# Second attention of a gated two-layer kernel: scores from halves of the rows, maxima of a pair added by one product

**Trace summary.** The page is one execution under the profiler, slowest core; times in us unless marked ns, Lnnn a source line. Parts: engine busy times, 40 slices in busy tenths (PEclk is TensorE's granted clock), DMA queues, the critical chain, the costliest instruction groups (busy, mean ns, idle before and its releaser), DMA issues. The chain is left out here.

```text
span 1001.4 us, 18177 instructions
## 1 busy us (share of the span) xinstructions
PE 831.4 (83%) x6485; PEld 615.7 (61%) x6500; DVE 725.2 (72%) x1338; ACT 596.1 (60%) x1143; POOL 171.6 (17%) x165
## 2 busy tenths in 40 slices
PE   1468999999999971999995899999999999559940
PEld 0256766766766750555552777787787887448830
DVE  6567777777777777799986577777777776464468
ACT  0975788788788764888884365465555556422210
POOL 5024243243243230000001110010010010000006
PEclk9879999999999985999998799999999999779975
DMA  8600000000000001400000000000000230000004
GB/s 307 222 11 12 22 12 12 21 10 10 21 10 11 2 1 46 84 1 0 0 1 10 22 11 23 11 10 21 11 10 10 49 75 1 1 1 0 0 1 168
DMA packets 20142, 31.42 MB, mean 31 GB/s; under 512 B 5185, under 2 KB 6337, under 8 KB 20097
## 3 DMA queue, kind: packets, MB, share of 16 engines
q1 hardware_dynamic: 19600, 30.76, 10.3%
q10 hardware_dynamic: 336, 0.07, 0.0%
q0 software_dynamic: 160, 0.00, 0.0%
HBM read 26.63 MB, written 4.19 MB: 31 GB/s over the span
## 5 line engine op out<-in xcount | busy, mean ns | idle before, releaser
L678 DVE TENSOR_REDUCE a_nmax<-a_pM 128x8 fp32r<-128x384 f32 x128 | 70.3, 549 | 72.2 <-PE a_pM L501 69.9
L480 POOL TENSOR_TENSOR a_VM<-a_vT,ones 32x544 f32<-32x544 f32 x64 | 87.2, 1362 | 179.0 <-DVE a_vT L717 175.4
L499 PE MATMUL a_pM<-a_KM,a_QD 128*128 128x192 f32 x512 | 114.5, 346 | 1.9 <-PEq L89 1.1
L524 PEld LDWEIGHTS a_pY<-a_ET,a_VM 128*64 128x64 f32 x2176 | 74.1, 141 | 47.7 <-issue 37.5
L499 PEld LDWEIGHTS a_pM<-a_KM,a_QD 128*128 128x128 f32 x512 | 82.5, 190 | 15.6 <-issue 9.0
L575 ACT ACTIVATE a_E<-a_pM 128x384 f32<-128x384 f32 x128 | 62.8, 491 | 43.7 <-PE a_pM L508 42.7
L524 PE MATMUL a_pY<-a_ET,a_VM 128*64 128x48 f32 (+2 forms) x2176 | 87.0, 228 | 0.6 <-ACT a_yraw L600 0.6
L1178 PE MATMUL a_pE<-a_QT,a_KB 128*128 128x256 f32 x256 | 82.2, 403 | 0.5 <-DVE a_nmaxT L1367 0.5
L686 DVE STREAM_TRANSPOSE a_ET<-a_E 128x1024 f32<-128x1024 f32 x64 | 78.2, 1224 | 0.0
L1371 DVE RECIPROCAL a_rec<-a_den 128x512 f32<-128x512 f32 x16 | 53.6, 3353 | 32.9 <-ACT a_den L1300 32.9
L1164 POOL TENSOR_TENSOR x<-x,a_gbo 128x512 f32 (+1 forms) x16 | 25.0, 1564 | 249.9 <-DVE a_xn L1343 247.4
(11 more groups left out here) (301 smaller groups left out, 1905.2 us busy)
## 6 DMA issues: line engine op xcount, KB each, us to landing
a_ctx<-in_ctx SPq DMA_DIRECT2D x32, 256.0 KB
x<-in_x SPq DMA_DIRECT2D x4, 1024.0 KB, 9.4
out<-x SPq DMA_DIRECT2D x16, 256.0 KB, 2.0
w_raw_down<-in_L_ffn_w_down SPq DMA_DIRECT2D x4, 688.0 KB, 14.1
w_raw_gate<-in_L_ffn_w_gate SPq DMA_DIRECT2D x1, 2560.0 KB, 18.9
w_raw_up<-in_L_ffn_w_up SPq DMA_DIRECT2D x1, 2560.0 KB, 17.4
f_codes<-in_L_ffn_codes SPq DMA_DIRECT2D x4, 512.0 KB, 8.5
a_wq_in<-in_L_xattn_Wq SPq DMA_DIRECT2D x1, 1024.0 KB, 5.7
```

What stands on the lines that cost most here:

```text
L480: pool.tensor_tensor(VM[rows, a, :, :, 0, n, :], vT[rows, :, :, :], ones, ALU.mult).then_inc(spread, 1)
L499: pe.matmul(p[:, i, :, :], QD[:, a, t, :, :].rearrange("p n t -> p (n t)"), KM[:, a, :, TB * t:TB * t + W0], start=(i == 0), stop=False, s ...
L524: mm = pe.matmul(pY[a][r // 2][rows, lo:hi], VM[:, a, j, r, :, :, :].rearrange("p e n d -> p (e n d)"), ET[:, r, at:at + hi - lo], start=( ...
L678: dve.tensor_reduce(nmax[:, m, :], pM[m % NBM][:, :, :, :].rearrange("p i r c -> p (i r) c"), AX.X, ALU.max, negate=True).then_inc(maxed, 1)
```

**Starting point.**

- median of 3 (range): 1000.86 us (999.68 to 1002.88)
- the profiled execution: time, span: 1003.16 us, 1001.4 us
- busy over the span: PE, PEld, DVE, ACT, POOL: 831.4, 615.7, 725.2, 596.1, 171.6 us
- 740 to 760 us, second attention: PE, DVE, ACT busy of 20 us: 19.60, 14.45, 11.26 us
- granted TensorE clock there: 1.00
- one tile (starts of two reciprocals, 740.68 and 759.79): 19.11 us

**Task.**

```python
Q = Q.reshape(B, S, NUM_KV, GROUPS, HEAD_DIM).transpose(0, 2, 3, 1, 4)
K = K.reshape(B, S, NUM_KV, HEAD_DIM).transpose(0, 2, 1, 3)
V = V.reshape(B, S, NUM_KV, HEAD_DIM).transpose(0, 2, 1, 3)
scores = jnp.einsum('bhgqd,bhkd->bhgqk', Q, K) * scale
w = jax.nn.softmax(scores, axis=-1)
y = jnp.einsum('bhgqk,bhkd->bhgqd', w, V)
x = x + jnp.tanh(g_xattn[1]) * (y.transpose(0, 3, 1, 2, 4).reshape(B, S, EMBED) @ Wo + bo)
```

**Modification.** Before, each of four calls of `scores` made two head pairs for one bank: a float32 product over all 128 rows and two products of 128 columns with `sel`, one for each pair of query groups. Now each of two calls makes four head pairs for both banks, in turn; each product reads only the 64 rows that hold its keys, and the maxima of a pair are added by one product of 256 columns. `nmax` is therefore transposed in two parts, and `nmaxT` holds the 16 rows of maxima twice, from partitions 0 and 64. The query projection is split in two, around the second call, and the exponential for the last bank goes ahead of the query copies.

```diff
--- before.py
+++ after.py
@@ -1114,9 +1114,9 @@
 
         VB = sb("VB", [P, 2, BPT, KP, 2, 2, HD])
         E = sb("E", [P, 2, 2, G * S])
-        nmax = sb("nmax", [P, BPT, 2, NKV])
-        nmaxT = sb("nmaxT", [P, P], F32R)
-        sel = sb("sel", [P, BPT, 2, KP, P], F32R)
+        nmax = sb("nmax", [P, 2, BPT, NKV])
+        nmaxT = sb("nmaxT", [P, G, S], F32R)
+        sel = sb("sel", [P, BPT, KP, P], F32R)
 
         den, rec, yraw = (sb(n, [P, BPT, G, S]) for n in ("den", "rec", "yraw"))
 
@@ -1168,20 +1168,22 @@
         def _(pe):
             pe.wait_ge(w_in.loaded, w_in.loads)
 
-            def scores(t, a, b, kh):
-
-                n = 4 * t + 2 * b + kh
+            def scores(t, a, b):
                 if not (isinstance(t, int) and t == 0 and b == 0):
-                    pe.wait_ge(exped, n - 1)
+                    pe.wait_ge(exped, 4 * t + 2 * b)
                 for j in range(2):
-                    kp = 2 * kh + j
-                    pe.matmul(pE[kh][:, j, :], KB[:, a, b, kp, :, :].rearrange("p e s -> p (e s)"),
-                              QT[:, a, b, :, :].rearrange("p g s -> p (g s)"), start=True, stop=False,
-                              skip_group_check=True)
-                    for gp in range(2):
-                        mm = pe.matmul(pE[kh][:, j, gp * 2 * S:(gp + 1) * 2 * S], sel[:, b, gp, kp, :], nmaxT[:, :],
-                                       start=False, stop=(gp == 1), skip_group_check=True)
-                mm.then_inc(keyed, 1)
+                    for kh in range(2):
+                        rows = slice(64 * kh, 64 * kh + 64)
+                        pe.matmul(pE[kh][:, j, :], KB[rows, a, b, 2 * kh + j, :, :].rearrange("p e s -> p (e s)"),
+                                  QT[rows, a, b, :, :].rearrange("p g s -> p (g s)"), start=(j == 0), stop=False,
+                                  skip_group_check=True)
+                for j in range(2):
+                    for kh in range(2):
+                        rows = slice(64 * kh, 64 * kh + 64)
+                        mm = pe.matmul(pE[kh][:, j, :], sel[rows, b, 2 * kh + j, :], nmaxT[rows, :, :].rearrange("p g s -> p (g s)"),
+                                       start=False, stop=True, skip_group_check=True)
+                        if j == 1:
+                            mm.then_inc(keyed, 1)
 
             def weigh(t, a, b, kh):
                 n = 4 * t + 2 * b + kh
@@ -1193,6 +1195,12 @@
                                    VB[:, a, b, 2 * kh + j, :, :, :].rearrange("p o e n -> p (o e n)"),
                                    E[:, kh, j, :], start=True, stop=True, skip_group_check=True)
                 mm.then_inc(weighed, 1)
+
+            def project_q(gs):
+                for g in gs:
+                    for k in range(KD):
+                        mm = pe.matmul(pX[:, g, :], wq[:, k, g, :], xT[:, k, :], start=(k == 0), stop=(k == KD - 1))
+                return mm
 
             def row_scores(it, b, gp):
                 pe.matmul(pM[gp][:, :, :].rearrange("p a b -> p (a b)"), QR[:, b, 2 * gp:2 * gp + 2, :].rearrange("p g s -> p (g s)"),
@@ -1218,10 +1226,12 @@
                     mm.then_inc(turned, 1)
                 if live(-1):
                     if not past(-1, 1):
-                        pe.wait_ge(vector_set, 2)
+                        pe.wait_ge(vector_set, 5)
                     pe.wait_ge(maxed, 4 * it)
-                    pe.transpose(pM[0][0:32, 0:2, :].rearrange("p a b -> p (a b)"), nmax[:, :, :, :].rearrange("p b g h -> p (b g h)"),
-                                 sh.ident[:, :]).then_inc(max_turned, 1)
+                    for gp in range(2):
+                        mm = pe.transpose(pM[0][0:BPT * NKV, 2 * gp:2 * gp + 2, :].rearrange("p a b -> p (a b)"),
+                                          nmax[:, gp, :, :].rearrange("p b h -> p (b h)"), sh.ident[:, :])
+                    mm.then_inc(max_turned, 1)
                 if live(0):
                     pe.wait_ge(cT_copied, it + 1)
                     for k in range(KD):
@@ -1231,21 +1241,19 @@
                     mm.then_inc(kv_done, 1)
                 if live(-1):
                     pe.wait_ge(max_copied, it)
-                    scores(it - 1, o, 0, 0)
-                    scores(it - 1, o, 0, 1)
-                    weigh(it - 1, o, 0, 0)
-                    scores(it - 1, o, 1, 0)
-                    weigh(it - 1, o, 0, 1)
+                    scores(it - 1, o, 0)
                 if live(0):
                     pe.wait_ge(xT_copied, it + 1)
                     if not past(0, 1):
                         pe.wait_ge(wq_sorted, KD)
-                    for g in range(G):
-                        for k in range(KD):
-                            mm = pe.matmul(pX[:, g, :], wq[:, k, g, :], xT[:, k, :], start=(k == 0), stop=(k == KD - 1))
-                    mm.then_inc(q_done, 1)
-                if live(-1):
-                    scores(it - 1, o, 1, 1)
+                    project_q((0, 1))
+                if live(-1):
+                    weigh(it - 1, o, 0, 0)
+                    weigh(it - 1, o, 0, 1)
+                    scores(it - 1, o, 1)
+                if live(0):
+                    project_q((2, 3)).then_inc(q_done, 1)
+                if live(-1):
                     weigh(it - 1, o, 1, 0)
                 if live(-2):
                     if not past(-2, 1):
@@ -1321,6 +1329,7 @@
                     act.activation(yh[:, :, :, :], yT[:, :, :, :], ACT.Copy).then_inc(y_high, 1)
                 if live(-1):
                     exp(it - 1, 1, 0)
+                    exp(it - 1, 1, 1)
                 if live(0):
                     act.wait_ge(q_done, it + 1)
                     for g in range(G):
@@ -1329,7 +1338,6 @@
                     if not past(0, 1):
                         act.activation(woh[:, :, :], wo[:, :, :], ACT.Copy).then_inc(wo_high, 1)
                 if live(-1):
-                    exp(it - 1, 1, 1)
                     if past(-1, 1):
                         act.wait_ge(normed, it - 1)
                     copy_y(it - 1, 0)
@@ -1346,11 +1354,13 @@
             normalize(0, 0)
 
 
-            rows = BPT * 2 * NKV
-            dve.tensor_copy(sel[:, :, :, :, :].rearrange("p b g k (e s) -> p (b g k e) s", e=2),
-                            sh.ident[:, 0:rows].rearrange("p (n a) -> p n a", a=1).broadcast_to([P, rows, S])).then_inc(vector_set, 1)
-            dve.memset(nmaxT[:, :].bitcast(F32), 0.0).then_inc(vector_set, 1)
-            dve.wait_ge(vector_set, 2)
+            for kh in range(2):
+                for b in range(BPT):
+                    at = 64 * kh + NKV * b + 4 * kh
+                    dve.tensor_copy(sel[:, b, 2 * kh:2 * kh + 2, :].rearrange("p k (e s) -> p (k e) s", e=2),
+                                    sh.ident[:, at:at + 4].rearrange("p (n a) -> p n a", a=1).broadcast_to([P, 4, S])).then_inc(vector_set, 1)
+            dve.memset(nmaxT[:, :, :].rearrange("p g s -> p (g s)").bitcast(F32), 0.0).then_inc(vector_set, 1)
+            dve.wait_ge(vector_set, 5)
             dve.wait_ge(zeroed, 2)
             for e in range(2):
                 dve.memset(VB[64 * e:64 * e + 64, :, :, :, 1, e, :].rearrange("p a b k n -> p (a b k) n"), 1.0)
@@ -1364,7 +1374,10 @@
                     dve.tensor_copy(xT[:, :, :], pX[:, :, :]).then_inc(xT_copied, 1)
                 if live(-1):
                     dve.wait_ge(max_turned, it)
-                    dve.tensor_copy(nmaxT[0:32, :], pM[0][0:32, 0:2, :].rearrange("p a b -> p (a b)")).then_inc(max_copied, 1)
+                    for kh in range(2):
+                        i = dve.tensor_copy(nmaxT[64 * kh:64 * kh + BPT * NKV, :, :].rearrange("p g s -> p (g s)"),
+                                            pM[0][0:BPT * NKV, 0:4, :].rearrange("p a b -> p (a b)"))
+                    i.then_inc(max_copied, 1)
                 if live(-2):
                     for b in range(BPT):
                         dve.wait_ge(y_copied[b], it - 1)
@@ -1415,7 +1428,7 @@
                     if live(0):
                         for gp in range(2):
                             dve.wait_ge(scored, 4 * it + 2 * b + gp + 1)
-                            dve.tensor_reduce(nmax[:, b, gp, :], pM[gp][:, :, :], AX.X, ALU.max, negate=True).then_inc(maxed, 1)
+                            dve.tensor_reduce(nmax[:, gp, b, :], pM[gp][:, :, :], AX.X, ALU.max, negate=True).then_inc(maxed, 1)
                     if b == 0 and live(-2):
                         t = it - 2
                         dve.wait_ge(out_done, t + 1)
```

**Estimate beforehand.** TensorE's second attention and a nearly equal second loop through the output projection bound it: 0.36 us a tile, 5 us over 14 tiles, plus about 2 us in first and last passes, -7 us: 994 us, within 985 to 1008.

**Effect.** The edit cost 0.59% of the run time.

The changed kernel takes 1007.12 us (median of 20 runs, 1003.09 to 1011.36), the kernel before 1001.26 us (20 runs beside them, 999.55 to 1007.12). The ratio is 1.0059, 95% interval 1.0045 to 1.0074: slower by 0.6%. The spans of the two profiled executions are 1006.6 and 1001.4 us, although TensorE is busy for 809.2 us instead of 831.4.

A forecast was written before the change was run, and what follows sets the result against it.

The forecast's parts named there:

- A second loop over ScalarE, VectorE and the projection: Second attention: copies of weighed values, reciprocal, normalized rows, yl and output projection limit the gain to 0.36 us a tile.
- The sum of -7 us: Whole kernel: 5 us over the 14 tiles where all stages overlap, about 2 us in first and last passes.
- the cheaper scores: Second attention's first and last passes, without the second loop: cheaper scores are worth about 2 us more.
- TensorE becomes idle for 2 to 3 us a tile: Just before the output projection: the rest of the saved TensorE work becomes idle time, 2 to 3 us a tile.
- the mechanism and a price: Output projection: most tiles fall to the lower clock after idle time, giving 1011 us; slower had chance 0.22.
- A fallen tile loses about 1.2 us: Output projection: each tile that falls to the lower clock loses about 1.2 us there.
- The one product of 256 columns saves at least 2 us a tile: Second attention's scores: one product replaces two, a pair costs about 0.35 us, 8 pairs save at least 2 us.
- overlap of half rows: Second attention's scores: if the two halves of the rows overlap, the saving is up to 4 us a tile.

The follow-up runs named there:

- the six trial kernels: On the changed kernel: both waits filled 0.9937, one filled 0.9933, all rows 0.9968; on the kernel before: 256-column product 0.9922, no maxima 0.9945, short query projection 1.0115.

**Why the prediction was wrong.**

I forecast 994 us, 7 us faster; the kernel came to 1007.12 us, 6 us slower. The main cause of the slower time: the change takes so much work off TensorE that it waits 1.18 and 0.94 us a tile just ahead of the output projection; its granted clock then falls to 0.50 in the projection, which lies on the loop that sets the pace, and a tile takes about 20.27 us instead of 18.72. In the profiled execution this happened in 9 of 13 tiles, some 14 us. Two runs show it from both sides. With products that nobody reads in the two waits, the clock stayed at 1.00, every tile took 18.7 us, and the time was 0.9937 of the kernel before (0.9919 to 0.9955). With three quarters of the query projection left out of the kernel before, and nothing of the change, the same waits came up and the time was 1.0115 of it (1.0083 to 1.0147): less work, slower.

Point by point:

- *A second loop over ScalarE, VectorE and the projection is nearly as long as TensorE's work, so a tile can gain only 0.36 us, from 19.11 to 18.75.* Right: tiles in which the clock holds take 18.7 us, in the changed kernel and, throughout, in five of the six trial kernels, whatever TensorE was spared. The sum of -7 us (5 in the full tiles, 2 in the first and last passes) was right for them: with the two waits filled the changed kernel took 5.9 us less than the kernel before (997.81 against 1003.70 us).
- *In the first and last passes the cheaper scores are worth about 2 us more.* Right: 2.7 us in the profiled execution.
- *TensorE becomes idle for 2 to 3 us a tile just before the projection.* Right: 2.12 us.
- *This idle time costs nothing in the likeliest case; only if most tiles fall to the lower clock does the time rise, to 1011 us.* This is the step that failed: the sum put this idle time at nothing, and it cost some 14 us (nine falls of about 1.55 us each), twice the 7 us that the rest gained. I named the mechanism and a price, and gave a slower kernel 0.22.
- *A fallen tile loses about 1.2 us*, a figure put down without its working. It lost 1.55 (20.27 - 18.72), and 9 tiles fell, where 1011 us, 17 above the forecast, takes 14 of them. With the low clock the first half of the projection with its row scores took 3.38 us (752.08 to 755.46), with the waits filled 1.96 (745.87 to 747.83): that is 1.42 of it.
- *The one product of 256 columns saves at least 2 us a tile, overlap of half rows comes on top.* The sum was near (four pairs in 1.30 us, where two took 1.31: 2.6 us a tile), its shares were wrong. With the product alone a pair went from 0.60 to 0.66 us down to 0.55, 0.4 to 0.9 us a tile; with the halves of the rows instead of all rows, in the same order, four pairs went from 2.20 to 1.30 us, 1.8 us a tile. I had split a pair by the recorded starts of its products, which gave the maxima 0.36 us; with the maxima left out a pair still took 0.455 us, so they were worth 0.15 to 0.2.

A row of the kernel before was a reason to give the fall more weight. In the first attention the clock of 0.53 at 81 us came soon after a wait of 2.14 us for a maximum, and I had put down 2 to 3 us of idle time for every tile; how much more weight, one fall did not say:

```profile
79.43 0.43 PE L508 MATMUL a_pM<-a_nmax,a_identR 128*128 128x384 f32 x1 [2.14 <-DVE a_nmax L678]
```

The Trainium skill, TensorE: Matmul & The Clock Gate, Part 1, says that the array's clock has two levels, 1.2 and 2.4 GHz, set by how busy TensorE has recently been; the windows here agree, with 0.50 in the projection of a fallen tile, and 1.00 throughout when the waits before it were filled. The Trainium skill, TensorEngine Tiling (Array Packing), Theoretical Speedup, gives up to 2x for contractions of 64 rows; measured here were 2.20 to 1.30 us for four pairs, 1.7x.

Left open: in both kernels whose clock fell, about 2.1 us of waits a tile stood just ahead of the projection, in two parts (1.18 and 0.94, 1.21 and 0.94). Waits between 1.1 and 2.1 us, one long wait, and waits elsewhere in the tile were not tried, and nothing here shows why the same waits lower the clock in some tiles and not in others.

The kernel with all rows in the new order has the same tile, 18.7 us, as the one with the 256-column product alone, but stands at 0.9968 and not 0.9922 of the kernel before. The full tiles are not the reason: the sums of their 13 intervals are 243.28 and 243.30 us. Of the 5.5 us between the two profiled executions, 2.6 lie ahead of the second attention and 1.8 behind its last reciprocal, where the two kernels do the same, and 1.1 in its first and last passes. Why those stretches differ was not tried.

**What to carry to other kernels.**

Where TensorE is not the only engine on the loop, work taken from it becomes waiting, and waiting just ahead of a long stretch of products cost more here than the work saved was worth: look at the granted clock by window, and at the sum of the waits in a row, before putting idle time down as free. In these kernels waits of 1.1 us in all left the clock alone and 2.1 us halved it, in most tiles but not in all. A smaller step, the 256-column product alone, took the whole gain that the loop allowed (tiles of 18.7 us, 995.41 against 1003.70 us).

**What the hardware showed unexpectedly.**

The fall is not the same from tile to tile: in one execution of the changed kernel four consecutive tiles fell, three held, and five fell again, with the same waits of 1.18 and 0.94 us. The times of its 20 executions go with their mean granted clock: the 11 at 0.919 to 0.921 took 1003.09 to 1007.91 us, the nine at 0.914 to 0.917 took 1007.92 to 1011.36. Only one was profiled, so that how many tiles fell in the others is not shown. And work that nobody reads is worth its place: nine products a tile in the waits made the program 1.2% faster than without them (0.9937 against 1.0059, each to the kernel before).
